# Silu on ScalarE in place of tanh and a VectorE product, in the second experts of a two-layer language-model tower

## The chip, the cores and the metric

One core of one Trainium2 chip runs the whole program. The metric is device time in microseconds (us) of one execution; less is better. Five engines work side by side and are joined by semaphores alone: TensorE (PE, with its weight loads PEld), VectorE (DVE), ScalarE (ACT), GpSimd (POOL) and SyncE (SP), which issues most of the DMAs.

## What is computed

Sixteen sequences of 512 tokens, width 192, go through an embedding, a state-space layer, a first layer of eight experts, attention with 12 heads, and a second layer of eight experts of width 128 beside a shared one. Only the last is touched:

```python
def _L1_ffn_ref(x, gate_weight, gate_bias, w1, w2, w3, sw1, sw2, sw3):
    ...
    weights, indices = _gate(x2, gate_weight, gate_bias)
    cw = jnp.zeros((T, E), x.dtype).at[jnp.arange(T)[:, None], indices].add(weights)
    h1 = jnp.einsum('td,eid->tei', x2, w1)
    h3 = jnp.einsum('td,eid->tei', x2, w3)
    h = jax.nn.silu(h1) * h3
    y = jnp.einsum('tei,edi,te->td', h, w2, cw)
    z = jax.nn.silu(x2 @ sw1.T) * (x2 @ sw3.T) @ sw2.T
    return (y + z).reshape(B, S, D)
...
h = h + _L1_ffn_ref(_layernorm(h, axis=-1), L1_ffn_gate_weight, ...)
```

silu(x) is x times sigmoid(x), which equals 0.5 x (1 + tanh(x / 2)).

## The kernel before

The program has three stages one after the other. The first (0 to about 4400 us) does embedding, state-space layer and routing. The second (to about 4890 us) runs the first experts on tiles of 128 routed tokens. The third, about 1940 us, does attention and the second experts, one batch of 512 tokens at a time, for NB = 16 batches; every token goes through all nine experts (E + 1, the shared one first), and `cw` weighs the results. The change is in the third stage alone.

Each engine has its own list of instructions in the third stage, written by its `batch(b, par, first, following)`. `in_turn` runs it for batch 0, then in a loop of 7 trips with batches b and b + 1 as its two halves (1 and 2, 3 and 4, ... 13 and 14), then for batch 15; batch 15's experts follow as a tail. Batch 0 has no experts yet, batch 15 no scores of a next batch.

A batch has two parts. The **attention part** is 12 steps. In each, PE writes four blocks of 512 scores, transposed and less their maximum, into the three banks of `psW` (L2130), ACT takes the exponential of each (`pT`, L1186, Exp), and PE multiplies with the values one step later (L2141). VectorE meanwhile normalises the next batch (`enter`), ranks the gate (`choose_experts`) and splits q and k into bf16 parts (`split`).

The **expert part** is nine turns, e = 0 ... 8, for the experts of batch b - 1. Into them are woven the *items* of batch b and b + 1, seven a turn: head transposes, values, output projection, the gate's logits, and the 48 scores of batch b + 1 (`("score", q)`), which are needed only for their row maxima. `ITEMS`, `ITEM_TURNS` and `PIECES` set by hand which item stands in which of the five places of a turn. All items pass through two PSUM banks in turn, `ITEM_BANKS = (psB, psC)`: PE may write an item's bank only when the item two before it has been taken (`wait_taken`). A score item is one matmul (L2070) and one maximum on DVE (L1557, `neg_max`). After 12 of them `split_maxima` follows, five small DVE steps.

One expert goes through this chain:

- PE: two products into `psW[:, e % 2]` (h1) and `psW[:, 2]` or `psY[:, 0]` (h2), L2115 and L2119; h1 raises `fp1`, h2 raises `fp`.
- ACT: `tanh_expert`, th = tanh(h1 / 2) into one of three buffers, L1177, raises `ftanh`.
- DVE: `silu_expert`, sl = (th + 1) h1, L1600, raises `fsilu`. It stands behind the items of the first three places of the turn.
- DVE: `gate_expert`, hid = 0.5 sl h2, L1609, raises `fhid`. It stands behind those of the fourth place.
- PE: `expert_out`, four matmuls of width 192 in the next turn, in two halves, L2104; raises `fout`.
- ACT: `take_expert`, y_e = cw times the result, four copies, L1170. POOL: adds y_e to `h_acc` (L937).

ACT's other work in the expert part are copies and the gate's tanh (L1157). SP lays q and k out through DRAM during the attention part and stores the result.

Of the kernel before, what the change touches and what calls it, by code (L numbers as in the profile page):

```python
# [11 lines left out]
ALU = mybir.AluOpType  # L12
ACT = mybir.ActivationFunctionType
# [3 lines left out]
NB = 16  # L17
# [104 lines left out]
def tower(nc, tok, emb, pos, in_w, conv_w, conv_b, xproj_w, xproj_dt, a_log, dt_bias, d_skip, out_w,  # L122
# [3 lines left out]
    with ctx:  # L126
# [3 lines left out]
        def ps(name, shape, dt=F32):  # L130
            return ctx.enter_context(nc.psum_tensor(name, shape, dt))

        def sig(name, per):
            return Signal(ctx.enter_context(nc.semaphore(name)), per)
# [93 lines left out]
        first = sb("first", [P, TC])  # L228
# [92 lines left out]
        th = sb("th", [P, 3, T])  # L321
        sl = sb("sl", [P, T])
        hid = [sb(f"hid{i}", [P, T]) for i in range(2)]
# [3 lines left out]
        psW = ps("psW", [P, 3, T])  # L327
# [124 lines left out]
        ftanh = sig("ftanh", E + 1)  # L452
        fsilu = sig("fsilu", E + 1)
        fhid = sig("fhid", E + 1)
# [47 lines left out]
        def pieces_of(e, following):  # L502

            turns = ITEM_TURNS[following]
            j = sum(turns[:e])
            pieces = []
            for n in PIECES[turns[e]]:
                pieces.append(list(range(j, j + n)))
                j += n
            return pieces  # L510
# [434 lines left out]
        def _(act):  # L945
# [227 lines left out]
            def tanh_expert(b, e):  # L1173
                act.wait_ge(fp1.sem, fp1.at(b, e + 1))
                if e >= 3:
                    act.wait_ge(fsilu.sem, fsilu.at(b, e - 2))
                act.activation(th[:, e % 3, :], psW[:, e % 2, :], ACT.Tanh, scale=0.5).then_inc(ftanh.sem, 1)  # L1177

            def batch(b, par, first, following):
                for i in range(HG * TC):  # L1180
# [33 lines left out]
            for e in range(E + 1):  # L1214
                tanh_expert(NB - 1, e)
                if e >= 1:
                    take_expert(NB - 1, 1, e - 1)
# [4 lines left out]
        def _(dve):  # L1222
# [281 lines left out]
            def split(b, which):  # L1504

                base = 7 * which
                if which == 1:
                    dve.wait_ge(qk_step.sem, qk_step.at(b, base))
                for k in range(KT):
                    dve.wait_ge(qkp.sem, qkp.at(b, 2 * which + k + 1))  # L1510
                    dve.tensor_scalar(qk_f[:, k, :], (Q_BANKS, K_BANKS)[which][k],
                                      HD ** -0.5 if which == 0 else 1.0, bqk_sb[:, which, k:k + 1],
                                      ALU.mult, ALU.add).then_inc(qk_step.sem, 1)
                dve.wait_ge(qk_step.sem, qk_step.at(b, base + 2))
                dve.tensor_copy(parts[which][:, 0, :, :], qk_f[:]).then_inc(qk_step.sem, 1)
                dve.wait_ge(qk_step.sem, qk_step.at(b, base + 3))
                dve.tensor_tensor(qk_r[:], qk_f[:], parts[which][:, 0, :, :], ALU.subtract).then_inc(qk_step.sem, 1)
                dve.wait_ge(qk_step.sem, qk_step.at(b, base + 4))
                dve.tensor_copy(parts[which][:, 1, :, :], qk_r[:]).then_inc(qk_step.sem, 1)
                dve.wait_ge(qk_step.sem, qk_step.at(b, base + 5))  # L1520
                dve.tensor_tensor(qk_f[:], qk_r[:], parts[which][:, 1, :, :], ALU.subtract).then_inc(qk_step.sem, 1)
                dve.wait_ge(qk_step.sem, qk_step.at(b, base + 6))
                dve.tensor_copy(parts[which][:, 2, :, :], qk_f[:]).then_inc(qk_step.sem, 1)
# [37 lines left out]
            def take_item(b, par, items, j, following):  # L1561

                kind, i = items[j]
                bank = ITEM_BANKS[j % 2]
                if kind == "heads":
                    take_heads(b, i, bank)
                elif kind == "values":
                    take_values(b + 1, i, bank)
                elif kind == "attended":
                    take_attended(b, par, i, bank)  # L1570
                elif kind == "score":
                    maximum(b + 1, i, bank)
                if (kind, i) == NORMALISE_AFTER[following] and not (isinstance(b, int) and b < 0):
                    normalise(n4, b, 0, xn, h_acc[par])
# [15 lines left out]
            def enter(b, par):  # L1590

                add_experts(b, h_in[par])
                moments(n3, b, 0, h_in[par])
                normalise(n3, b, 0, xn, h_in[par])

            def silu_expert(b, e):
                dve.wait_ge(ftanh.sem, ftanh.at(b, e + 1))
                if e >= 1:
                    dve.wait_ge(fhid.sem, fhid.at(b, e))
                dve.scalar_tensor_tensor(out=sl[:], in0=th[:, e % 3, :], scalar=1.0, in1=psW[:, e % 2, :],  # L1600
                                         op0=ALU.add, op1=ALU.mult).then_inc(fsilu.sem, 1)

            def gate_expert(b, e):
                dve.wait_ge(fsilu.sem, fsilu.at(b, e + 1))
                dve.wait_ge(fp.sem, fp.at(b, e + 1))
                if e >= 2:
                    dve.wait_ge(fout.sem, fout.at(b, 2 * (e - 1)))
                h2 = psW[:, 2, :] if e % 2 == 0 else psY[:, 0, :]
                dve.scalar_tensor_tensor(out=hid[e % 2][:], in0=sl[:], scalar=0.5, in1=h2,  # L1609
                                         op0=ALU.mult, op1=ALU.mult).then_inc(fhid.sem, 1)  # L1610

            def batch(b, par, first, following):

                def copy_group(g):
                    dve.wait_ge(pv.sem, pv.at(b, TC * (g + 1)))
                    dve.tensor_copy(og[:, g, :], (psB, psC)[g % 2][:]).then_inc(og_c.sem, 1)

                if following:
                    enter(b + 1, 1 - par)
                if not first:  # L1620
                    choose_experts(b + -1, cw[1 - par])
                dve.wait_ge(h_free3.sem, h_free3.at(b, 1))
                dve.tensor_tensor(h_acc[par][:], h_in[par][:], bo_sb[:].unsqueeze(1).to_broadcast([P, TC, D]), ALU.add).then_inc(based.sem, 1)
                copy_group(0)
                if following:
                    split(b + 1, 0)
                copy_group(1)
                if following:
                    split(b + 1, 1)
                copy_group(2)  # L1630
                for e in range(E + 1):
                    pieces = pieces_of(e, following)
                    for piece in pieces[0:3]:
                        for j in piece:
                            take_item(b, par, ITEMS[following], j, following)
                    if not first:
                        silu_expert(b + -1, e)
                    for j in pieces[3]:
                        take_item(b, par, ITEMS[following], j, following)
                    if not first:  # L1640
                        gate_expert(b + -1, e)
                    for j in pieces[4]:
                        take_item(b, par, ITEMS[following], j, following)
# [46 lines left out]
            for j in range(len(FIRST_ITEMS)):  # L1690
                take_item(-1, 1, FIRST_ITEMS, j, True)
            in_turn(dve, batch)
            choose_experts(NB - 1, cw[1])
            for e in range(E + 1):
                silu_expert(NB - 1, e)
                gate_expert(NB - 1, e)


# [517 lines left out]
```

## Time and profile before

| | us |
|---|---|
| timed runs | 6841.92, 6848.74, 6853.59 |
| median | 6848.74 |
| profiled execution | 6833.1 |
| its span | 6831.3 |

Busy time of the profiled execution by stage, in us:

| stretch | length | PE | DVE | ACT | POOL | granted PE clock |
|---|---|---|---|---|---|---|
| 0 to 4400, state-space layer | 4400 | 3906 | 3877 | 3975 | 4004 | 0.97 |
| 4400 to 4890, first experts | 490 | 399 | 113 | 122 | 87 | 0.90 |
| 4890 to 5100, start of stage 3, batch 0 | 210 | 133 | 130 | 40 | 6 | 0.65 |
| 5100 to 6690, batches 1 to 14 | 1590 | 1407 | 1063 | 687 | 252 | 0.97 |
| 6690 to 6831, batch 15 and tail | 141 | 119 | 51 | 65 | 36 | 0.93 |

Busy means that an instruction is in work on the engine; the granted clock is a share of TensorE's full 2.4 GHz, and it knows two levels, 1.0 and 0.5. A batch of the fourth line takes 112.6 us from its first half's to its second half's attention part, and 115.9 us across the loop's branch. In a timeline, the bracket at a row's end is the time that the engine sat idle just before it, and whose instruction ended the idle time.

### The profile page before, as it was taken

The numbers are of one execution on the slowest core, as the hardware profiler recorded it, in microseconds if no ns is written. First come the engines' busy times: TensorE is split into PE (matmuls) and PEld (weight loads), VectorE is DVE, ScalarE is ACT, GpSimd is POOL, SyncE is SP. The second block draws the span as 40 slices with busy tenths as digits, with TensorE's granted clock in tenths as the row PEclk, the third lists the DMA queues.
The fourth block names the chain that finished last, engine by engine and source line by source line (L and its number), as shares of the span: only waits on it lengthen the run. The fifth ranks groups of instructions, "written<-read, shape, count | busy, mean of one in ns | idle before, by whom it ended". The sixth has DMA issues, their size and how long they took to land.

```text
span 6831.3 us, 119959 instructions
## 1 busy us (share of the span) xinstructions
PE 5965.2 (87%) x40310; PEld 4575.1 (67%) x40311; DVE 5233.8 (77%) x5430; ACT 4888.7 (72%) x9250; POOL 4384.8 (64%) x2632
## 2 busy tenths in 40 slices
PE   6889889898898898898988989669788888888888
PEld 5888788888887887888888888546424343434344
DVE  4898898988988998989989889612366666666664
ACT  5989999899899899998998999523234444444444
POOL 4999999999999999999999999612101111111112
PEclk9999999999999999999999999889879999999999
DMA  1111121111111211111111112131222121212120
GB/s 53 70 70 66 68 74 65 70 66 68 70 72 62 75 67 69 67 72 70 66 68 70 72 62 73 54 93 36 49 38 46 40 47 37 49 37 49 37 50 8
DMA packets 174171, 405.84 MB, mean 59 GB/s; under 512 B 18256, under 2 KB 133072, under 8 KB 140768
## 3 DMA queue, kind: packets, MB, share of 16 engines
q1 hardware_dynamic: 163744, 377.64, 18.6%
q0 software_dynamic: 9792, 20.10, 1.0%
q8 instruction: 353, 5.78, 0.4%
q14 instruction: 282, 2.31, 0.1%
HBM read 348.46 MB, written 49.22 MB: 58 GB/s over the span
## 4 chain that ended last, share of the span: by engine, by line
POOL 40%; PE 27%; issue 19%; DVE 8%; ACT 3%; SPq 1%; DMA 1%; POOLq 0%; DVEq 0%; ACTq 0%
POOL state L832 36%; PE psW L2115 3%; PE psW L1936 3%; DVE neg_max L1557 3%; POOL b_diag L836 2%; PE psW L2130 2%; PE psW L2119 2%; ACT pT L1186 2%; PE psB L2141 2%; DVE state L1293 2%; PE psY L1946 1%; PE psYT L1744 1%; PE psD L1734 1%; PE psB L2070 1%; POOL x_sorted L845 1%
## 5 line engine op out<-in xcount | busy, mean ns | idle before, releaser
L832 POOL TENSOR_TENSOR state<-state,c_ring 128x1024 f32<-128x1024 f32 x1536 | 3655.0, 2403 | 290.0 <-DVE state L1293 286.9
L1293 DVE TENSOR_TENSOR_SCAN state<-decay,psD 128x1024 f32<-128x1024 f32 x1536 | 3417.3, 2271 | 332.6 <-PE psD L1735 201.0
L974 ACT ACTIVATE decay<-dt,a_neg 128x511 f32<-128x511 f32 x3072 | 2037.7, 713 | 309.4 <-DVE state L1293 307.5
L1734 PE MATMUL psD<-ident,dT 128*128 128x128 f32 x9216 | 1571.2, 280 | 337.8 <-DVE state L1293 323.6
L985 ACT ACTIVATE dT<-uT,bT 128x384 f32<-128x384 f32 x3072 | 1706.8, 605 | 0.9 <-PE psD L1735 0.9
L1744 PE MATMUL psYT<-ident,state 128*128 128x128 f32 x12288 | 1627.5, 277 | 57.6 <-POOL state L832 41.4
L1744 PEld LDWEIGHTS psYT<-ident,state 128*128 128x128 f32 x12288 | 1413.5, 143 | 87.8 <-POOL state L832 79.0
L1734 PEld LDWEIGHTS psD<-ident,dT 128*128 128x128 f32 x9216 | 1108.5, 144 | 516.3 <-DVE state L1293 413.3
L1735 PE MATMUL psD<-b_diag,uT 128*128 128x128 f32 x6144 | 1211.5, 280 | 0.0
L1735 PEld LDWEIGHTS psD<-b_diag,uT 128*128 128x128 f32 x6144 | 951.5, 195 | 0.0
L788 POOL TENSOR_TENSOR rstd<-vare,neg_half 128x4 f32<-128x4 f32 x32 | 32.4, 1012 | 999.9 <-DVE vare L1279 999.9
L1186 ACT ACTIVATE pT<-psW 128x512 f32<-128x512 f32 x768 | 394.0, 604 | 169.6 <-PE psW L2130 169.2
L1177 ACT ACTIVATE th<-psW 128x512 f32<-128x512 f32 x144 | 86.0, 597 | 437.1 <-PE psW L2119 436.7
L1557 DVE TENSOR_REDUCE neg_max<-psB 128x1 f32<-128x512 f32 x399 | 273.5, 686 | 116.5 <-PE psB L2070 114.7
L937 POOL TENSOR_TENSOR h<-h,y_e 128x768 f32<-128x768 f32 x72 | 130.2, 1809 | 319.0 <-ACT y_e L1170 319.0
L937 POOL TENSOR_TENSOR h_acc<-h_acc,y_e 128x768 f32<-128x768 f32 x72 | 130.1, 1806 | 317.8 <-ACT y_e L1170 317.8
L2130 PE MATMUL psW<-qs,ks 99*128 99x512 bf16 x768 | 248.5, 406 | 92.5 <-ACT pT L1186 75.0
L1557 DVE TENSOR_REDUCE neg_max<-psC 128x1 f32<-128x512 f32 x369 | 252.9, 685 | 94.7 <-PE psC L2070 94.2
L1462 DVE SCALAR_TENSOR_TENSOR xt_sl<-xt_th,psW 128x512 f32<-128x512 f32 x72 | 49.5, 688 | 355.1 <-ACT xt_th L1105 355.1
L1170 ACT ACTIVATE y_e<-psY,cw 128x192 f32<-128x192 f32 x576 | 208.3, 418 | 149.7 <-PE psY L2104 144.0
L2130 PEld LDWEIGHTS psW<-qs,ks 99*128 99x128 bf16 x768 | 63.3, 98 | 337.6 <-ACT pT L1186 268.4
L912 POOL DMA_INDIRECT y_tok<-xt_y,xt_num x72 | 70.8, 983 | 311.6 <-ACT xt_y L1111 307.2
(316 smaller groups left out, 7106.6 us busy)
## 6 DMA issues: line engine op xcount, KB each, us to landing
c_ring<-c_dram SPq DMA_DIRECT2D x256, 1024.0 KB, 4.7
parts_dram<-parts SPq DMA_DIRECT2D x32, 576.0 KB, 4.0
qs<-parts_dram SPq DMA_DIRECT2D x96, 192.0 KB, 6.2
ks<-parts_dram SPq DMA_DIRECT2D x96, 192.0 KB, 6.1
xt_in<-x_sorted SPq DMA_DIRECT2D x72, 96.5 KB, 2.0
h_in<-h_dram SPq DMA_DIRECT2D x17, 384.0 KB, 3.4
y_in<-y_tok SPq DMA_DIRECT2D x17, 384.0 KB, 4.1
w_sb<-w SPq DMA_DIRECT2D x4, 1536.0 KB, 19.9
```

Of the source, the lines that this page charges most:

```text
L832: pool.tensor_tensor(state[v % STATES][:], state[v % STATES][:], by, ALU.mult).then_inc(weighed.sem, 1)
L937: pool.tensor_tensor(h_acc[par][:], h_acc[par][:], y_e[e % 2][:], ALU.add).then_inc(facc.sem, 1)
L974: last = act.activation(decay[v % DECAYS][:, j, 1:T], dt[par][:, m, 1:T], ACT.Exp, scale=a_neg[:, m, n:n + 1])
L985: act.activation(dT[n % DRIVES][:, c, :], uT[par][:, c, :], ACT.Copy, scale=bT[par][:, c, n:n + 1]).then_inc(driven_a.sem, 1)
L1170: act.activation(y_e[e % 2][:, c, :], psY[:, 1 + c // 2, (c % 2) * D:(c % 2 + 1) * D], ACT.Copy, scale=cw[par][:, c, w:w + 1]).then_inc(fe ...
L1186: act.activation(pT[i % PSLOTS][:, r, :], psW[:, q % 3, :], ACT.Exp).then_inc(pexp.sem, 1)
L1293: dve.tensor_tensor_scan(flat(state[v % STATES]), flat(decay[v % DECAYS]), flat(psD[v % 2]), 0.0, ALU.mult, ALU.add).then_inc(scanned.sem, 1)
L1557: dve.tensor_reduce(neg_max[:, c, hd:hd + 1], bank[:], AX.X, ALU.max, negate=True).then_inc(mx.sem, 1)
L1734: pe.transpose(psD[v % 2][:, j, c * P:(c + 1) * P], dT[n % DRIVES][:, c, m * P:(m + 1) * P], ident[:])
L1735: mm = pe.matmul(psD[v % 2][:, j, (TC - 1) * P:], uT[par][:, TC - 1, m * P:(m + 1) * P], b_diag[n % DRIVES][:], start=True, stop=True)
L1744: mm = pe.matmul(block_of(c, m), state[v % STATES][:, j, c * P:(c + 1) * P], ident[:], is_transpose=True, start=False, stop=(n == NS - 1), ...
L2130: pe.matmul(psW[:, q % 3, :], ks[par][0:99, HPG * g + r, kc * P:(kc + 1) * P], qs[par][0:99, HPG * g + r, :], start=True, stop=True).then_ ...
```

## The change

ACT computes silu(h1) itself, with the activation function Silu, into the same three buffers `th`. DVE's `silu_expert` and its three calls are taken out, and `gate_expert` multiplies `th` by h2 in one two-operand product (L1602 of the changed file). The activation raises `fsilu`, and it waits for `fhid` three experts back before it writes its buffer again, since hid is now its reader.

```diff
--- before.py
+++ after.py
@@ -1173,8 +1173,8 @@
             def tanh_expert(b, e):
                 act.wait_ge(fp1.sem, fp1.at(b, e + 1))
                 if e >= 3:
-                    act.wait_ge(fsilu.sem, fsilu.at(b, e - 2))
-                act.activation(th[:, e % 3, :], psW[:, e % 2, :], ACT.Tanh, scale=0.5).then_inc(ftanh.sem, 1)
+                    act.wait_ge(fhid.sem, fhid.at(b, e - 2))
+                act.activation(th[:, e % 3, :], psW[:, e % 2, :], ACT.Silu).then_inc(fsilu.sem, 1)
 
             def batch(b, par, first, following):
                 for i in range(HG * TC):
@@ -1593,21 +1593,13 @@
                 moments(n3, b, 0, h_in[par])
                 normalise(n3, b, 0, xn, h_in[par])
 
-            def silu_expert(b, e):
-                dve.wait_ge(ftanh.sem, ftanh.at(b, e + 1))
-                if e >= 1:
-                    dve.wait_ge(fhid.sem, fhid.at(b, e))
-                dve.scalar_tensor_tensor(out=sl[:], in0=th[:, e % 3, :], scalar=1.0, in1=psW[:, e % 2, :],
-                                         op0=ALU.add, op1=ALU.mult).then_inc(fsilu.sem, 1)
-
             def gate_expert(b, e):
                 dve.wait_ge(fsilu.sem, fsilu.at(b, e + 1))
                 dve.wait_ge(fp.sem, fp.at(b, e + 1))
                 if e >= 2:
                     dve.wait_ge(fout.sem, fout.at(b, 2 * (e - 1)))
                 h2 = psW[:, 2, :] if e % 2 == 0 else psY[:, 0, :]
-                dve.scalar_tensor_tensor(out=hid[e % 2][:], in0=sl[:], scalar=0.5, in1=h2,
-                                         op0=ALU.mult, op1=ALU.mult).then_inc(fhid.sem, 1)
+                dve.tensor_tensor(hid[e % 2][:], th[:, e % 3, :], h2, ALU.mult).then_inc(fhid.sem, 1)
 
             def batch(b, par, first, following):
 
@@ -1633,8 +1625,6 @@
                     for piece in pieces[0:3]:
                         for j in piece:
                             take_item(b, par, ITEMS[following], j, following)
-                    if not first:
-                        silu_expert(b + -1, e)
                     for j in pieces[3]:
                         take_item(b, par, ITEMS[following], j, following)
                     if not first:
@@ -1692,7 +1682,6 @@
             in_turn(dve, batch)
             choose_experts(NB - 1, cw[1])
             for e in range(E + 1):
-                silu_expert(NB - 1, e)
                 gate_expert(NB - 1, e)
```

On ACT the built program also has instructions that the diff doesn't show: ACT_TABLE_LOAD, which brings in the set of functions that the next activation needs. In the third stage there was none. Two places, first at the end of the expert part in the loop's first half, where y_e is the last expert's weighed result and pT the next batch's exponentials:

```order
 L1170 ACTIVATE y_e<-psY,cw 128x192 x4
 L1183 REGISTER_ALU
+L1186 ACT_TABLE_LOAD
 L1186 ACTIVATE pT<-psW 128x512
 L1183 REGISTER_ALU
```

A load now stands between the last copy and the first exponential. The same load stands right behind the loop's branch (L515) for its first half, and once behind the loop. Second, on ACT again, the end of the attention part and the first expert's activation, where th is the expert's activated h1:

```order
 L1186 ACTIVATE pT<-psW 128x512
 L1174 REGISTER_ALU
+L1177 ACT_TABLE_LOAD
 L1177 ACTIVATE th<-psW 128x512
 L1152 ACTIVATE xnT<-psB 96x512
```

A load now stands between the last exponential and the first expert's activation. No load stands at the gate's tanh or at any other activation of the stage. On DVE, the last expert's turn in the loop's first half, before (neg_max are the maxima of score items, sl the silu product, hid the gated product):

```order
L1557 TENSOR_REDUCE neg_max<-psC 128x1
L1600 SCALAR_TENSOR_TENSOR sl<-th,psW 128x512
L1556 REGISTER_ALU
L1557 TENSOR_REDUCE neg_max<-psB 128x1
L1607 REGISTER_ALU
L1609 SCALAR_TENSOR_TENSOR hid<-sl,psW 128x512
L1556 REGISTER_ALU
L1557 TENSOR_REDUCE neg_max<-psC 128x1
```

and the same turn on DVE after the change:

```order
L1557 TENSOR_REDUCE neg_max<-psC 128x1
L1556 REGISTER_ALU
L1557 TENSOR_REDUCE neg_max<-psB 128x1
L1600 REGISTER_ALU
L1602 TENSOR_TENSOR hid<-th,psW 128x512
L1556 REGISTER_ALU
L1557 TENSOR_REDUCE neg_max<-psC 128x1
```

The product between the two maxima is gone, and hid reads th where it read sl. PE's, POOL's and SP's instructions stand as before.

## Rows read from the trace of the kernel before

**Rows 1.** Busy time by stretch, batches 1 to 14; columns PE, PEld, DVE, ACT, POOL, clock

```profile
5100.00:6690.00 1590.00, 1407.05 (x6246) 619.45 (x6246) 1062.92 (x2316) 686.84 (x1456) 252.42 (x152) 0.97 0.23 43
```

**Rows 2.** PE's score matmuls, 5100 to 6690; behind the bars: busy, mean ns, idle before

```profile
L2070 PE MATMUL psB<-ks,qs 96*128 96x512 bf16 x350 | 138.7, 396 | 53.1 <-DVE neg_max L1557 53.1
L2070 PE MATMUL psC<-ks,qs 96*128 96x512 bf16 x322 | 123.7, 384 | 27.7 <-DVE neg_max L1557 26.2
```

**Rows 3.** Timeline of DVE, the last expert's turn; start, duration

```profile
5659.27 0.68 DVE L1557 TENSOR_REDUCE neg_max<-psC 128x1 f32<-128x512 f32 x1
5659.86 0.68 DVE L1600 SCALAR_TENSOR_TENSOR sl<-th,psW 128x512 f32<-128x512 f32 x1
5660.46 0.68 DVE L1557 TENSOR_REDUCE neg_max<-psB 128x1 f32<-128x512 f32 x1
5661.06 0.68 DVE L1609 SCALAR_TENSOR_TENSOR hid<-sl,psW 128x512 f32<-128x512 f32 x1
```

**Rows 4.** Timeline of PE in one expert part, four of its waits for DVE

```profile
5609.23 0.39 PE L2070 MATMUL psC<-ks,qs 96*128 96x512 bf16 x1 [0.80 <-DVE neg_max L1557]
...
5647.85 0.39 PE L2070 MATMUL psB<-ks,qs 96*128 96x512 bf16 x1 [1.67 <-DVE neg_max L1557]
...
5661.20 0.39 PE L2070 MATMUL psB<-ks,qs 96*128 96x512 bf16 x1 [0.53 <-DVE neg_max L1557]
5661.87 1.56 PE L2104 MATMUL psY<-f_sb,hid 128*128 128x192 f32 x8 [0.28 <-DVE hid L1609]
```

**Rows 5.** Timeline of PE in the tail, two of its waits for hid

```profile
6785.42 2.39 PE L2104 MATMUL psY<-f_sb,hid 128*128 128x192 f32 x8 [2.71 <-DVE hid L1609]
...
6819.21 1.57 PE L2104 MATMUL psY<-f_sb,hid 128*128 128x192 f32 x8 [0.63 <-DVE hid L1609]
```

**Rows 6.** Timelines of ACT and DVE, the tightest expert: th and its hid

```profile
5620.34 0.60 ACT L1177 ACTIVATE th<-psW 128x512 f32<-128x512 f32 x1
...
5622.89 0.68 DVE L1609 SCALAR_TENSOR_TENSOR hid<-sl,psY 128x512 f32<-128x512 f32 x1
```

**Rows 7.** Timelines of ACT and PE where the attention part of batch 6 starts

```profile
5593.34 0.60 ACT L1177 ACTIVATE th<-psW 128x512 f32<-128x512 f32 x1 [4.78 <-PE psW L2119]
...
5662.82 1.38 ACT L1170 ACTIVATE y_e<-psY,cw 128x192 f32<-128x192 f32 x4 [1.60 <-PE psY L2104]
5664.09 4.01 ACT L1186 ACTIVATE pT<-psW 128x512 f32<-128x512 f32 x8
5668.40 0.59 ACT L1142 ACTIVATE nm_T<-psY 12x512 bf16<-12x512 bf16 x1 [0.30 <-PE psY L2013]
...
5664.74 2.34 PE L2130 MATMUL psW<-qs,ks 99*128 99x512 bf16 x5 [0.66 <-ACT pT L1186]
```

**Rows 8.** Timeline of ACT around a table load in the first stage

```profile
4056.36 1.11 ACT L985 ACTIVATE dT<-uT,bT 128x384 f32<-128x384 f32 x2
4057.49 1.28 ACT L1034 ACT_TABLE_LOAD   x1
4058.78 1.49 ACT L1034 ACTIVATE work_a<-work_b 128x1536 f32<-128x1536 f32 x1
```

**Rows 9.** Timelines of ACT and PE at the loop's branch, start of batch 7

```profile
5775.30 1.38 ACT L1170 ACTIVATE y_e<-psY,cw 128x192 f32<-128x192 f32 x4 [1.60 <-PE psY L2104]
5778.75 4.03 ACT L1186 ACTIVATE pT<-psW 128x512 f32<-128x512 f32 x8 [2.06 <-PE psW L2130]
5784.35 0.59 ACT L1142 ACTIVATE nm_T<-psY 12x512 bf16<-12x512 bf16 x1 [1.58 <-PE psY L2013]
...
5778.32 0.82 PE L2130 MATMUL psW<-qs,ks 99*128 99x512 bf16 x3 [2.41 <-issue]
```

**Rows 10.** Busy time and granted clock: batch 6 start, batch 7 start, behind a gate

```profile
5664.00:5670.00 6.00, 4.46 (x26) 1.39 (x29) 5.38 (x17) 5.70 (x13) 2.25 (x2) 1.00 0.22 68
5779.00:5785.00 6.00, 5.74 (x21) 1.49 (x20) 4.35 (x18) 4.42 (x10) 1.02 (x1) 0.51 0.21 68
5626.00:5629.00 3.00, 3.00 (x5) 1.07 (x5) 0.83 (x2) 0.00 (x0) 0.00 (x0) 0.52 0.00 0
```

## The prediction

> **What bounds the kernel now.** I read the busy table by stage first. The change lies wholly in the last stage (attention and second experts, from about 4890 us), so only waits there can pay. In its middle, 14 of the 16 batches, TensorE (PE) is busy 1407 of 1590 us and VectorE (DVE) 1063, ScalarE (ACT) 687 [rows 1]. PE is the bound, and a change elsewhere is worth only the PE idle time that it removes.
>
> Next, what ends PE's idle time in that stretch. The score matmuls of line 2070 wait 53.1 us (bank psB) and 27.7 us (psC) [rows 2], nearly all for DVE's neg_max. That makes the two engines a ring: PE writes a score block into psB or psC, DVE reduces it, and only then may the bank be written again. Whatever DVE does between two reductions can hold PE back.
>
> The timeline of one batch (experts of batch b-1 beside the scores of b+1) shows which instruction that is. DVE starts its 512-column instructions 0.60 us apart: a reduction at 5659.27, the silu product (L1600) at 5659.86, a reduction at 5660.46, hid at 5661.06 [rows 3]. The product takes one full slot between two reductions. PE waits right after it in each of eight places: 0.80, 1.67 and 0.53 us stand in [rows 4], and five more of the same pattern are 0.29, 0.48, 0.43, 0.54 and 0.54. A ninth wait of 0.28 is for hid itself [rows 4].
>
> **Change on VectorE: the product goes.** Removing it moves everything behind it on DVE up by one slot of 0.60 us. A PE wait shorter than that vanishes, and PE's own previous matmul is late next; a longer one shrinks by 0.60. Walking through the batch in that way: 0.60 of the 0.80; 0.28 of the 0.29; 0.48; 0.43; 0.54; 0.60 of the 1.67 (there the five small steps of split_maxima stay in front); 0.54; 0.53. Of the last 0.28, PE arrives 0.53 earlier while hid is ready only 0.60 earlier, so 0.07 is left. Sum 4.07 us. The first expert's product costs PE nothing (DVE waits for PE around it). 14 batches x 4.07 = **57.0 us gained**.
>
> In the tail, where no scores run beside the experts, PE waits for hid behind the chain ACT, product, hid. There the product is a whole step, start to start about 0.72: 0.71 in batch 15's second expert; 1.45 at the 2.71 us wait [rows 5] (once before choose_experts, since hid of expert 8 comes earlier, and once after it); 0.63 at the last expert [rows 5]. Together **2.8 us gained**.
>
> What replaces the product: gate_expert becomes a plain product of th and psum instead of a three-operand one on the same 128x512 operands. I take the same 0.68 us [rows 3]. Silu is one activation of the shape of tanh, 0.60 us [rows 6]; the trace has no Silu. Exp and copies on this shape stand at 0.50 a piece in a run of eight [rows 7]. Were Silu longer, it would have cover: in the tightest expert tanh ends at 5620.94 and hid would now start at 5622.30 (5622.89 less a slot) [rows 6], 1.36 us of slack, so I cost it at nothing up to a duration of about 2 us. A Silu beyond that would hold gate_expert on DVE, with the reductions queued behind it and PE behind those. The new wait of the activation for fhid three experts back instead of fsilu is for something long done.
>
> **Change on ScalarE: table loads.** The order of instructions shows what the diff does not: Silu and Exp are not in one table. A load stands before the first Exp of each attention part and before the first Silu of each expert part. The gate's tanh gets none. Executed: 4 in each of 7 trips of the loop and 2 after it, 30 in all.
>
> Price of one: 1.28 us, 0.02 behind the activation before it and 0.01 ahead of the next [rows 8]. The 15 loads before the first Silu follow the last Exp, where ACT then idles 4.78 us for PE [rows 7]: hidden; if that cover were gone they would cost 1.28 each. The first of the 15 before Exp falls in a long wait for PE at the start of batch 1: hidden.
>
> Eight of them (batches 2, 4 ... 14, and 15) are bare. The y_e copies end at 5664.20 and the first Exp starts at 5664.09, overlapped, with no idle [rows 7], although PE's scores are ready; eight Exps then run back to back and PE waits for them (0.66 already now). With the load the first Exp starts at 5664.20 + 0.02 + 1.28 + 0.01 = 5665.51, 1.42 later, and the attention part, in which PE and ACT alternate, moves with it. 8 x 1.42 = **11.4 us lost**.
>
> Six stand at the loop's branch (batches 3, 5 ... 13). There PE itself restarts 2.41 us late, and ACT idles 2.06 us before its Exp [rows 9]. The load comes behind ACT's own branch, which the trace doesn't show. If ACT is back at once, the load is hidden (0); if only when PE is, it costs 1.28. DVE and PE are both back late, so I take 1.1. 6 x 1.1 = **6.6 us lost** (0 to 7.7).
>
> Here a rule of the skill speaks against the change. The trace first: 1.28 us per load and no gap around it [rows 8]. The Trainium skill, ScalarE: Activation LUTs, section What ACT_TABLE_LOAD costs, gives the same load and adds a drain of about 1.38 us, 2.66 us for every switch. By the page, as an estimate, the 14 exposed loads would cost 19 us more than I count. The trace does not bear the drain out.
>
> **Change on the clock.** At the loop's branch PE's granted clock falls from 2.4 to 1.2 GHz: mean 0.51 over six us, against 1.00 at a bare boundary [rows 10]. It shows in Exp to nm_T: 5784.35 - 5778.75 = 5.60 against 5668.40 - 5664.09 = 4.31 [rows 7, 9], and 0.2 more behind it, 1.5 us. What came before it is 2.41 us of idle. After the change a bare boundary has 0.66 + 1.42 = 2.08 us of idle and then scores paced by ACT. An idle of 1.67 is not followed by a fall (the clock is 1.00 behind it in every batch looked at); that of 2.71 in the tail is, its eight matmuls take 2.39 us where the same eight take 1.57 later [rows 4, 5]. 2.08 lies between; with thin work behind it I put it nearer to 2.41. Price 0 to 3.0 each (half of the six us, were they all on work that PE bounds); I take 1.5. 8 x 1.5 = **12.0 us lost**.
>
> **Sum.** -57.0 - 2.8 + 11.4 + 6.6 + 12.0 = -29.8 us. The profiled execution took 6833.1 us (span 6831.3), so 6803 for it. The median of the three timed runs is 6848.7, 15.6 above the profiled one, and I apply the same difference to it: 6848.7 - 29.8 = **6819 us**, -0.44%.
>
> **Rivals.** (a) The clock doesn't fall at the bare boundaries. For it: eight of eight keep it now, and the busy stretch ahead of them is dense. Against: the new idle is three times as long. -41.8: 6807; with the branch loads hidden too, -48.4: 6800.
>
> (b) A switch costs about twice its row, a stall as long as the load again on each of the 14 exposed loads: 14 x 1.28 = 18 more, -12: 6837. Against it are the gaps of 0.01 and 0.02 [rows 8]. It is the page's rule above in this kernel's terms.
>
> (c) The change doesn't do what it says for PE: the freed slot is used up because the wait is at bottom for something else (the next score is written no earlier, since its bank or its operands bind). Half the 57 gone: -1: 6847. Against it: in each place the reduction right behind the product is the named releaser, and its input was ready before.
>
> (d) Slower: low clock. The load at all 14 boundaries lets the clock fall with the stretch on PE-bound work (14 x 3.0 = 42), and the low stretch that already follows the gate's 8-column matmuls, 3 us at 0.52 [rows 10], doubles (half of it each, 14 x 1.5 = 21). 63 instead of 12: +21, 6870. It decides from a clock cost of 41.8 us for no change and 55.5 for slower, 4 us per batch. For it: falls do follow thin stretches now. Against: each PE wait removed beside the scores makes PE denser.
>
> **How the numbers follow.** Forecast 0.50, (a) 0.25, (b) 0.10, (c) 0.07, (d) 0.08. Within 0.2% (13.7 us, about what a measurement of this kernel can tell from no change) means above 6835. (b) and (c) are "same", with a little of the forecast's upper end; (d) is slower. Faster 0.74, same 0.17, slower 0.09. Range: down to 6799, case (a) with hidden branch loads; up to 6842, past (b), and past the forecast with 3.0 us per fall (6831). It leaves out (d) and part of (c).
>
> **What would show it.** Right: L1600 gone; PE's idle at line 2070 for neg_max down by about half; 30 more table loads of 1.28 us, the ones before th hidden; the first Exp 1.42 us behind y_e; batches 2 to 3 us shorter; clock 0.5 in the us after a bare boundary. Wrong: Silu rows above 2 us or reductions that wait for ACT; a gap beside the loads; PE waits of 0.5 us at line 2070 still there (c); low clock in more than 8 us of a batch (d).

## The result and the profile after the change

| | before | after | difference | ratio, 95% interval |
|---|---|---|---|---|
| median of 4 runs each | 6845.33 us | 6799.85 us | -45.5 us | 0.9932, 0.9914 to 0.9949 |
| taken again, 11 runs before, 6 after | 6847.93 us | 6797.67 us | -50.3 us | 0.9921, 0.9909 to 0.9934 |
| profiled execution | 6833.1 us | 6803.27 us | -29.8 us | - |

The kernel is faster, by 0.68%, where 0.44% was forecast: a ratio of 0.9956, outside the interval. The direction and the parts were right, the size was too small. That the two profiled executions differ by just the forecast 29.8 us is chance: the one of before was early when the changed code began. Its first `th` starts at 5136.1 us, in a second profiled execution of the same kernel (6847.88 us) at 5149.3, and in the changed kernel at 5145.7. So the two stages that the change doesn't touch hand on a difference of some 10 us from run to run, and the effect has to be read inside the third stage.

First batches 1 to 14, whose stretch is now 1560 us long against 1590 [rows 1]. Columns: PE, PEld, DVE, ACT, POOL, the granted clock, DMA.

```profile
5100.00:6660.00 1560.00, 1416.78 (x6261) 621.61 (x6260) 1012.74 (x2213) 726.18 (x1489) 251.73 (x152) 0.96 0.24 44
```

PE's busy time even rose a little; what went is its idle time, as the prediction wanted. The groups of PE's score matmuls, to be laid beside [rows 2] (behind the bars: busy, mean ns, idle before them and its releaser):

```profile
L2059 PE MATMUL psB<-ks,qs 96*128 96x512 bf16 x350 | 138.6, 396 | 26.3 <-DVE neg_max L1557 26.2
L2059 PE MATMUL psC<-ks,qs 96*128 96x512 bf16 x323 | 126.3, 391 | 4.6 <-DVE neg_max L1557 2.9
```

80.8 us of idle are down to 30.9. DVE's timeline in the last expert's turn of the same batch as [rows 3] has one instruction less between the maxima, and hid takes 0.68 us from two operands as it did from three:

```profile
5656.83 0.68 DVE L1557 TENSOR_REDUCE neg_max<-psC 128x1 f32<-128x512 f32 x1
5657.43 0.68 DVE L1557 TENSOR_REDUCE neg_max<-psB 128x1 f32<-128x512 f32 x1
5658.02 0.68 DVE L1602 TENSOR_TENSOR hid<-th,psW 128x512 f32<-128x512 f32 x1
5658.62 0.68 DVE L1557 TENSOR_REDUCE neg_max<-psC 128x1 f32<-128x512 f32 x1
```

PE's waits in that expert part, beside [rows 4]. These four are all that are left:

```profile
5609.40 0.39 PE L2059 MATMUL psB<-ks,qs 96*128 96x512 bf16 x1 [0.88 <-DVE neg_max L1557]
5610.00 0.39 PE L2059 MATMUL psC<-ks,qs 96*128 96x512 bf16 x1 [0.21 <-DVE neg_max L1557]
...
5646.01 0.39 PE L2059 MATMUL psB<-ks,qs 96*128 96x512 bf16 x1 [1.00 <-DVE neg_max L1557]
...
5658.83 1.56 PE L2093 MATMUL psY<-f_sb,hid 128*128 128x192 f32 x8 [0.28 <-ACT y_e L1170]
```

The 1.67 shrank to 1.00, the 0.53 is gone. The 0.28 in front of the last `expert_out` kept its length and changed its releaser: hid is no longer late, y_e is.

On ACT the answers for two lines of code (durations are minimum/median/maximum in ns) show the function and both kinds of load:

```profile
L1177 ACT ACTIVATE th<-psW x144: 597/597/599, 5145.7 to 6787.4; 128x512 f32<-128x512 f32 x144
L1177 ACT ACT_TABLE_LOAD  x15: 1283/1283/1283, 5141.0 to 6695.3; - x15
...
L1186 ACT ACT_TABLE_LOAD  x15: 1283/1283/1283, 5094.9 to 6664.3; - x15
```

Silu on this shape costs what tanh cost, 597 ns. The timelines of ACT and PE where batch 6 starts (a bare boundary, beside [rows 7]) and where batch 7 starts (the loop's branch, beside [rows 9]):

```profile
5659.78 1.38 ACT L1170 ACTIVATE y_e<-psY,cw 128x192 f32<-128x192 f32 x4 [1.00 <-PE psY L2093]
5661.18 1.28 ACT L1186 ACT_TABLE_LOAD   x1
5662.47 4.03 ACT L1186 ACTIVATE pT<-psW 128x512 f32<-128x512 f32 x8
...
5663.13 2.57 PE L2119 MATMUL psW<-qs,ks 99*128 99x512 bf16 x5 [2.08 <-ACT pT L1186]
...
5770.27 1.38 ACT L1170 ACTIVATE y_e<-psY,cw 128x192 f32<-128x192 f32 x4 [1.00 <-PE psY L2093]
5773.71 1.28 ACT L1186 ACT_TABLE_LOAD   x1 [2.05 <-issue]
5775.00 4.03 ACT L1186 ACTIVATE pT<-psW 128x512 f32<-128x512 f32 x8
```

At the bare boundary Exp starts 1.31 us behind the end of y_e, where it had overlapped it by 0.11: 1.42 us, and PE idles 2.08 us, both as forecast. At the branch ACT is itself away for 2.05 us, and only then does it load. From one batch to the next it takes 111.6 us on average (5145.7 to 6596.5, 13 batches) instead of 114.2.

### The profile page after: what moved, and what is told of

It reads as the page before. It is cut to its first block, busy times and chain, and to the rows that moved or that the text cites. A ratio compares the mean times of both kernels' runs of the same rounds, so it can differ in the third digit from the quotient of the medians.

```text
span 6801.3 us, 119716 instructions
## 1 busy us (share of the span) xinstructions
PE 5972.1 (88%) x40310; PEld 4580.1 (67%) x40311; DVE 5174.4 (76%) x5286; ACT 4927.9 (72%) x9280; POOL 4383.9 (64%) x2632
## 4 chain that ended last, share of the span: by engine, by line
POOL 40%; PE 30%; issue 18%; DVE 6%; ACT 5%; SPq 1%; DMA 1%; POOLq 0%; ACTq 0%; DVEq 0%
POOL state L832 36%; PE psW L2104 3%; PE psW L1925 3%; PE psY L2093 2%; POOL b_diag L836 2%; PE psW L2108 2%; PE psW L2119 2%; ACT pT L1186 2%; PE psB L2130 2%; DVE state L1293 2%; DVE neg_max L1557 1%; PE psB L2059 1%; PE psY L1935 1%; PE psC L2059 1%; PE psYT L1733 1%
## 5 line engine op out<-in xcount | busy, mean ns | idle before, releaser
L912 POOL DMA_INDIRECT y_tok<-xt_y,xt_num x72 | 70.8, 983 | 312.6 <-ACT xt_y L1111 308.2
```

## Where the 46 us came from

ACT's rows cut the third stage into pieces without a gap: the **expert part** (first `th` of a batch to the end of its last y_e), the **boundary** (to the first Exp behind it), the **attention part** (to the next first `th`), 14 of each, and the **tail** (from batch 15's first `th`). Eight of the 14 boundaries are bare, six hold the loop's branch. "Low clock" is time at 1.2 GHz in the same stretch, from windows of 2 us: twice their length times the part of the clock that is missing. All in us.

| kernel | expert | boundary | attention | tail | sum | low clock: expert, boundary and attention, tail |
|---|---|---|---|---|---|---|
| before | 991.7 | 11.7 | 585.0 | 97.1 | 1685.5 | 47.6, 40.8, 13.6 |
| before, second profile | 993.1 | 12.2 | 584.6 | 97.1 | 1687.0 | 51.0, 40.8, 13.7 |
| after | 933.8 | 30.8 | 589.7 | 91.5 | 1645.8 | 57.8, 57.8, 6.8 |
| after, second profile | 930.5 | 30.7 | 590.0 | 91.4 | 1642.6 | 51.0, 61.2, 6.8 |
| product out, no loads | 919.4 | 10.9 | 588.5 | 89.8 | 1608.6 | 23.8, 47.6, 3.4 |
| loads, product kept | 1004.1 | 31.2 | 594.1 | 97.1 | 1726.5 | 74.8, 74.8, 13.7 |
| load placed early | 928.7 | 9.4 | 591.6 | 89.7 | 1619.3 | 34.0, 57.8, 3.4 |
| slot back in turn 0 | 919.4 | 12.3 | 586.7 | 89.7 | 1608.0 | 23.8, 44.2, 3.4 |
| slot back in turn 8 | 937.0 | 11.9 | 590.1 | 92.8 | 1631.8 | 47.6, 54.4, 10.2 |

The stage lost 39.8 us from the first profile of before to the first of after, 44.4 between the second ones. Two executions of one kernel agree in it within 1.5 and 3.2 us. Of the 45.5 and 50.3 us between the medians, some 6 us have no place in this table. They lie within what the stages ahead differ by from run to run, and I don't explain them.

The clock has to be split off, since it differs between batches of one kernel. Three windows of 12 us around the gate's 8-column matmuls in three batches of the changed kernel (columns as above):

```profile
6402.00:6414.00 12.00, 12.00 (x55) 6.93 (x55) 8.16 (x18) 3.96 (x11) 3.60 (x2) 1.00 0.01 2
6513.00:6525.00 12.00, 12.00 (x52) 6.91 (x50) 7.39 (x16) 3.92 (x11) 1.84 (x2) 0.86 0.01 2
6624.00:6636.00 12.00, 12.00 (x44) 6.50 (x43) 5.79 (x14) 2.60 (x8) 1.80 (x1) 0.72 0.00 1
```

A mean of 0.86 over 12 us is 3.4 us at half clock, 0.72 is 6.7. PE is busy throughout and gets through 55, 52 and 44 matmuls. The expert parts of these batches are 64.76, 66.44 and 67.86 us long: 1.68 and 1.42 us for each further 3.4 us at half clock, 0.46 us for each one. Between 66.4 and 67.9, where most batches lie, it is about 0.43, which I use below.

## The experiments

Four questions were open: is the gain the freed slot in the ring of PE and DVE, or merely less work on DVE; do the loads cost what their rows say; what does the clock add; and can the load be hidden.

**The product out, no loads.**

```diff
-                act.activation(th[:, e % 3, :], psW[:, e % 2, :], ACT.Silu).then_inc(fsilu.sem, 1)
+                act.activation(th[:, e % 3, :], psW[:, e % 2, :], ACT.Tanh).then_inc(fsilu.sem, 1)
```

> The changed kernel with Tanh (no scale) where Silu stood, so that no table load is needed; the gate then multiplies by tanh(h1), not silu(h1), and the result is another. It is the removal alone. Theory A: expert parts 58 us shorter as in the changed kernel, boundaries and attention parts as before, so 60 to 66 us less than before and 20 to 26 us less than the changed kernel. Theory C (Silu itself, or the loads, help in the expert part): the expert parts are 10 us or more longer than the changed kernel's.

Measured: 6772.33 us, ratio to before 0.9886 (0.9872 to 0.9900), -75.6 us. The removal alone is worth more than the 60 to 66 us that I had expected. Its expert parts are only 65.07 us (one of two batches) and 66.27 (the other) against 70.8, and the windows tell why they alternate: no low clock in the first, 3.4 us in the second, where in before's first profile every batch had 3.4. At equal clock the gain is 70.82 - 66.27 = 4.55 us in a batch, not 4.07. The stage has 27 us less of low clock than before, some 12 us at 0.43, and 14 x 4.5 + 2.8 + 12 = 78 against 76.9 in the table. So part of the gain is clock that came back. That denser work on PE brings it back is not shown; a run further down speaks against it.

It also shows that a load isn't needed for a fall. The 12 us behind two bare boundaries of this kernel (the clock is the third number from the end), and PE's first wait in the second of them:

```profile
5645.00:5657.00 12.00, 9.87 (x56) 2.69 (x57) 10.29 (x37) 10.57 (x22) 2.82 (x2) 1.00 0.11 36
5207.00:5219.00 12.00, 10.15 (x49) 2.54 (x53) 10.28 (x37) 9.59 (x21) 2.82 (x2) 0.86 0.11 36
```

```profile
5207.60 2.56 PE L2119 MATMUL psW<-qs,ks 99*128 99x512 bf16 x5 [0.66 <-ACT pT L1186]
```

Two of its eight bare boundaries fall, with the 0.66 us of idle that before's boundary has [rows 7].

**The loads, product kept.** The kernel before, with the function exchanged. It computes (silu(h1) + 1) h1 h2 / 2 and has the 30 loads.

```diff
-                act.activation(th[:, e % 3, :], psW[:, e % 2, :], ACT.Tanh, scale=0.5).then_inc(ftanh.sem, 1)
+                act.activation(th[:, e % 3, :], psW[:, e % 2, :], ACT.Silu).then_inc(ftanh.sem, 1)
```

> The kernel before with Silu where Tanh stood on ScalarE, and the product kept on VectorE; what is computed is (silu(h1) + 1) h1 h2, not the reference's. It is the table loads alone. Theory A: expert parts as before (992 us in sum), boundaries 19 us longer in sum, and 0 to 12 us of clock at the bare boundaries: 19 to 31 us slower than before. Theory D (the loads are dearer, a stall beside each): more than 35 us slower.

Measured: 6888.67 us, 1.0054 (1.0041 to 1.0066), +40.7 us. ACT's timeline at a bare boundary, and the window behind it:

```profile
5686.36 1.38 ACT L1170 ACTIVATE y_e<-psY,cw 128x192 f32<-128x192 f32 x4 [1.60 <-PE psY L2104]
5687.76 1.28 ACT L1186 ACT_TABLE_LOAD   x1
5689.06 1.08 ACT L1186 ACTIVATE pT<-psW 128x512 f32<-128x512 f32 x2
```

```profile
5687.00:5699.00 12.00, 8.90 (x44) 2.12 (x42) 10.28 (x37) 10.14 (x21) 2.85 (x2) 0.86 0.11 36
```

That is above the 35 us from which I had said that the loads are dearer than their rows (theory D). But the rows show something else. The boundaries grew by 19.5 us: 1.42 at each bare one, 1.35 on average at each branch. There is no gap beside a load and no second stall. That is rival (b) gone. The Trainium skill, ScalarE: Activation LUTs, section What ACT_TABLE_LOAD costs, gives a load of about 1.28 us and a drain of about 1.38 us for every switch. This trace shows the load and no drain. The rest of the +40.7 goes with the clock: it falls behind all eight bare boundaries, none before, and behind the gate it stays low for 6.8 us in ten of the 14 batches (3.4 in two, not at all in two), where it was 3.4 in each. Low clock rose by 61 us and the remaining time by 21.6, 0.35 us for each.

**The slot put back, once where it should cost and once where it should not.** Both are the first experiment with one copy of 512 columns on DVE per batch, at the place of the old product, in turn 8 of the expert part or in turn 0.

```diff
+            def filler(b, e):
+                dve.wait_ge(fsilu.sem, fsilu.at(b, e + 1))
+                dve.wait_ge(fslot.sem, fslot.at(b, 0))
+                dve.tensor_copy(sl[:], psW[:, e % 2, :]).then_inc(fslot.sem, 1)
...
+                    if not first and following and e == 8:
+                        filler(b + -1, e)
```

> As the run before it, with the copy put back in turn 8 instead, the same busy time in another place. Theory A: the wait of the last score item comes back, 0.60 us more in each expert part at equal low clock (66.87 with one stretch, 65.67 with none), 8.4 in all. Theory F: the same as the run before it.

> The removal alone (Tanh in place of Silu, product out; e1) with one 512-column copy out of PSUM put back on VectorE in turn 0 of each of the 14 expert parts, where the product of the first expert stood. Theory A (only the place in the ring counts): VectorE waits for TensorE there, so the expert parts stay as in e1 at equal low clock (66.27 us with one stretch of 3.4, 65.07 with none), 0 us. Theory F (VectorE's busy time as such counts): 0.6 us more in each, 8 in all.

Measured, one run each: 6780.65 us with the copy in turn 8, 6766.98 with it in turn 0. The expert parts of turn 0 are 919.40 us together, without any copy 919.39: a DVE instruction of 0.68 us outside the ring is free, fourteen times. In turn 8 a batch with 3.4 us of low clock takes 66.87 us against 66.27, the slot of 0.60. Its only one with no low clock takes 65.43, against 65.07 in the first experiment and 64.77 in the one such batch of the changed kernel, so there it is 0.36 or 0.67. In all the expert parts grew by 17.6 us, more than the 14 slots (8.4) that I had expected, and low clock behind the gate is 24 us more; the third stage grew by 23.8. Low clock in the whole stage is 112 us here and 102 in the kernel before, though PE idles 50 us less in this one's expert parts (53 against 103). So denser work does not always win clock back. And behind the bare boundaries, with no load and with the same 0.66 us of PE's idle, the clock falls at five of eight here, at one of eight with the copy in turn 0. The same batch's last turn on PE, in turn 0's kernel and then in turn 8's:

```profile
5646.20 0.38 PE L2067 MATMUL psC<-ks,qs 96*128 96x512 bf16 x1
5646.52 0.39 PE L2067 MATMUL psB<-ks,qs 96*128 96x512 bf16 x1
5647.19 1.56 PE L2101 MATMUL psY<-f_sb,hid 128*128 128x192 f32 x8 [0.28 <-ACT y_e L1171]
```

```profile
5645.60 0.38 PE L2067 MATMUL psC<-ks,qs 96*128 96x512 bf16 x1
5646.52 0.39 PE L2067 MATMUL psB<-ks,qs 96*128 96x512 bf16 x1 [0.54 <-DVE neg_max L1558]
5647.19 1.56 PE L2101 MATMUL psY<-f_sb,hid 128*128 128x192 f32 x8 [0.28 <-DVE hid L1608]
```

This pair also shows what my sum missed. The score at 5646.52 comes 0.92 us behind the last one with the wait and 0.32 behind it without: the wait costs 0.60 us, and its row says 0.54. The bracket counts from the modelled end of the matmul before, 0.38 us after its start, while a matmul that doesn't wait starts already 0.32 after it. A recorded wait understates what its removal gives by that overlap, here 0.06 us.

**The load placed early.** One exponential of a single column ahead of the last expert's copies, in batches 1 to 14. It makes ACT load its table there, where ACT waits for PE anyway.

```diff
+        small_exp = sb("small_exp", [P, 1])
...
                 if not first:
+                    if following:
+                        act.activation(small_exp[:], neg_half[:, 0:1], ACT.Exp)
                     take_expert(b + -1, 1 - par, E)
```

> The changed kernel with one tiny Exp (128x1 into a tile of its own) on ScalarE ahead of the last expert's four y_e copies, in batches 1 to 14. The load of the Exp table then stands in ScalarE's wait for TensorE (1.0 us idle there in the changed kernel) and, at the loop's branch, ahead of the branch. Theory A: load and tiny Exp take about 1.5 us, so y_e and the first Exp come 0.5 us late instead of 1.42: 0.9 us gained at each of 8 bare boundaries, 1.2 at each of 6 branches, and the clock stays up at the bare ones (5 falls of 1.3): 15 to 21 us less than the changed kernel, 57 to 65 less than before. Theory E (the load only moves: late y_e copies hold TensorE and GpSimd back by as much): within 5 us of the changed kernel.

Measured: 6774.65 us, 0.9888 (0.9874 to 0.9902): 73 us faster than before and 23 faster than after, a little more than I had expected. ACT and PE at the boundary into batch 6:

```profile
5653.56 1.28 ACT L1210 ACT_TABLE_LOAD   x1
5654.85 0.20 ACT L1210 ACTIVATE small_exp<-neg_half 128x1 f32<-128x1 f32 x1
5654.96 1.34 ACT L1171 ACTIVATE y_e<-psY,cw 128x192 f32<-128x192 f32 x4
5656.17 4.03 ACT L1187 ACTIVATE pT<-psW 128x512 f32<-128x512 f32 x8
...
5656.84 2.56 PE L2122 MATMUL psW<-qs,ks 99*128 99x512 bf16 x5 [1.04 <-ACT pT L1187]
```

The load fills the idle time ahead of the copies. They start 0.4 us late for it (65.45 us for an expert part without low clock, against 65.07); behind them Exp overlaps y_e as it did before the change. The boundaries cost 9.4 us instead of 30.8, and the clock behind the gate is low for 34 us instead of 58 (51 in after's second profile). Behind the bare boundaries I had expected it to stay up; it falls at six of eight, after only 1.04 us of idle. Of the kernels that do the whole computation, this is the fastest.

**Each kernel once more.** Before and after, unchanged, in other executions.

> The changed kernel itself, timed beside the next three. Theory A (the slot): the product's slot of 0.60 us on VectorE stood in the ring of TensorE and VectorE, and taking it out gives TensorE 58 us in the 14 expert parts and some 5 us in the tail; the table loads take back 19 us and the clock 5 us. Expected again: about 40 us less in the last stage, 36 to 55 us less in the timed median. Theory B (luck of the clock): part of the gain is that the low-clock stretches fell better in that one execution; then the last stage differs from the first profile by 5 us or more.

> The kernel before once more, for a second trace of it. Theory A: last stage the same within 2 us from the first th to the last y_e (1685.5 us), with one low-clock stretch of 3.4 us behind the gate in each expert part and none at the bare boundaries; what differed between the profiled 6833 and the median 6848 lies in the first two stages. Theory B (luck of the clock): another pattern of low stretches and a last stage 5 us or more off.

They gave after's second line in both tables and before's second profile. Before's third stage came again within 1.5 us, after's within 3.2. Of before's 14 expert parts one had 6.8 us of low clock this time, where I had expected 3.4 in each. In both profiles of after the clock falls behind five of the eight bare boundaries, in none of before's two; the gate's low stretch lasts 6.8 us in some batches of either after, and in other batches each time. So what the clock takes in one execution is good to some 3 us.

## Why the prediction was right in kind and too small

The gain in the medians was 45.5 us and not 29.8. Of the missing 15.7 some 10 lie in the third stage; the others have no place in the rows that I can show. The step that failed most is the clock behind the bare boundaries, priced at 12.0 us, where it took 5.9; next to it the freed slot, priced too small by 5.3, and the tail. That the median came out at the low end of the range, which stood for rival (a) with hidden branch loads (6800), does not mean that this case held: the clock fell at five places and the branch loads cost 7.6 us. Each term in the profiled pair, in us:

| term | forecast | measured | from |
|---|---|---|---|
| freed slot, 14 expert parts | -57.0 | -62.3 | -57.9 in the table, of which the +4.4 below is taken out |
| tail | -2.8 | -5.6 | 97.1 to 91.5 |
| loads, 8 bare boundaries | +11.4 | +11.4 | 1.42 each |
| loads, 6 at the branch | +6.6 | +7.6 | 1.27 each |
| clock behind bare boundaries | +12.0 | +5.9 | their attention parts: five falls of eight |
| attention parts behind the branch | 0 | -1.2 | 259.4 to 258.2 |
| clock behind the gate | 0 | +4.4 | low clock 47.6 to 57.8 us, at 0.43 |
| sum | -29.8 | -39.8 | |

The missing 10.0 us are 5.3 (slot) + 2.8 (tail) + 6.1 (clock behind the bare boundaries) + 1.2 (attention behind the branch) - 1.0 (loads at the branch) - 4.4 (clock behind the gate).

- **What bounds, and by what ring: right.** The copy put back in turn 8 costs 0.60 us, in turn 0 nothing. DVE's busy time outside the ring is worth nothing, and rival (c), a slot used up by PE's own wait, falls: PE's waits at its score matmuls fell by 50 us.
- **The walk through the batch: right wait by wait, 0.4 us short in sum.** Six of the nine waits gave 0.05 to 0.09 us more than I took from their rows, because a row starts at the modelled end of the matmul before. The last one gave nothing: I let it shrink by 0.07 with hid, and y_e holds it. The slot freed 4.45 us in a batch instead of 4.07: 14 x 0.38 = 5.3 of the missing 10.
- **The loads: right.** 1.42 us was forecast and measured at a bare boundary; 1.1 was guessed and 1.27 measured at the branch, at the upper end of 0 to 1.28. There ACT comes back 2.05 us after its last copy, and the load stands behind its branch. Of the low clock that follows each branch, 5.8 us in all now lie ahead of the first Exp, where before there was none; the six attention parts are 1.2 us shorter, which the sum didn't have.
- **The clock behind the bare boundaries: the step that failed most.** I took it to fall at all eight, at 1.5 us each, from the nearness of 2.08 us of idle to 2.41. It fell at five, at 0.9 to 1.3 each, 5.9 in all: 6.1 us of the missing 10. The second profile of after has five falls again, 6.2 us. Two windows of 12 us from the changed kernel, behind the same kind of boundary (PE's idle 2.09 and 2.08 us), one without a fall and one with it:

```profile
5437.00:5449.00 12.00, 8.36 (x46) 2.16 (x45) 10.25 (x37) 10.83 (x21) 2.82 (x2) 1.00 0.11 36
5661.00:5673.00 12.00, 8.90 (x43) 2.16 (x43) 10.26 (x37) 10.03 (x19) 2.82 (x2) 0.86 0.11 36
```

- At the same idle time and with the same work behind it, it goes either way. Nor is an idle time of 2 us needed: without loads, at 0.66 us, it fell at two of eight places in one kernel and at five of eight in another, as often as with the loads. So the longer idle time, my reason for the term, is neither needed for a fall nor enough for one. The forecast and rival (a) were one case, with a share of the eight between them, and I had no place for that in the chances. What sets which boundary falls is still open.
- **The clock elsewhere: not in the sum.** I had it only in rival (d), as a doubling in every batch (21 us). It doubled in four of 14 batches and vanished in one, 4.4 us. In the tail it went the other way. Its two waits, beside [rows 5]:

```profile
6757.36 1.57 PE L2093 MATMUL psY<-f_sb,hid 128*128 128x192 f32 x8 [1.33 <-DVE hid L1602]
...
6789.16 1.54 PE L2093 MATMUL psY<-f_sb,hid 128*128 128x192 f32 x8 [0.32 <-ACT y_e L1170]
```

- The 2.71 became 1.33 (I had 1.45 less); the 0.63 became 0.32 only, y_e being late next. What the sum lacks is that the eight matmuls behind the first take 1.57 us where they took 2.39: low clock in the tail halved, 13.6 to 6.8 us, which at 0.43 is 2.9, about what came on top.
- **The reference point.** Before's profiled run was 15.6 us below its median, and I put the difference on the forecast, which was right: the effect belongs on the median. But that run was no typical one in its first 5136 us, and two runs of the untouched part differ by 13 us. The forecast of 6803 for the profiled execution was met to 0.3 us by two differences of 10 us that cancel, so a forecast can't be judged by one execution.
- **Slower, rival (d): no.** But the loads alone, without the slot they were bought with, do make the kernel slower, by 40.7 us. Half of that came with 61 us more of low clock, so the mechanism was real.

The edits don't add up exactly: -75.6 alone and +40.7 alone make -34.9, together they gave -45.5 and -50.3. In the stage, all taken from before's first profile, it is -35.8 against -39.8 and -42.9. Low clock explains the direction: the loads alone bring 61 us more of it; on top of the removal, 48 more.

## What to carry to other kernels

In a ring of two engines, look for the third party's instruction that stands between two of the ring's own; only it is worth removing. A wait longer than the slot gives the whole slot, start to start; a shorter one vanishes and gives a little more than the idle time of its row (0.60 for 0.54). When a new function brings table loads, put a one-column activation of the next function where ScalarE waits anyway: the load goes with it. Price the clock as a share of the places, not as all or none, and compare single batches at equal low clock: in one pair here 8.4 us of slots became 23.8 us of the stage.

## What the runs showed of the hardware

- Silu on 128x512 costs 597 ns, as tanh. No load stood between it and the copies or the gate's tanh, one stood at each change to Exp and back; before, with tanh and Exp, the stage had none.
- A table load is 1283 ns in 30 of 30 rows, exposed it costs 1.42 us where the activations had overlapped by 0.11. It starts 0.02 us behind the activation before it and doesn't wait for what its own activation waits for (the first stands at 5141.0, its th at 5145.7), but in the built order it stands behind the loop's branch.
- With matmuls paced by ScalarE behind it, the granted clock falls after as little as 0.66 us of PE's idle: at none of eight places before, in two profiles, and at two, one and five of eight in the three kernels without loads. After 1.04 us it was six of eight; after 2.08 us five of eight, or eight of eight where the product was kept. What decides is not shown. In mixed code a us at 1.2 GHz costs 0.35 to 0.46 us.
